# Loading the projection's x in twelve 768-pixel loads through three slots instead of 24 of 384 through six

**Profile.** One profiled execution on the slowest core, in us unless ns is written; L12 is line 12 of the kernel. 1 busy time (PEld: TensorE's weight loads), 2 busy tenths in 40 slices (PEclk: granted clock), 3 DMA queues, 4 the chain that ended last, 5 costly groups with the idle time before them and its releaser, 6 DMA issues.

```text
span 5073.7 us, 93921 instructions
## 1 busy us (share of the span) xinstructions
PE 4487.3 (88%) x39234; PEld 3548.2 (70%) x39234; DVE 3170.5 (62%) x4351; ACT 2234.1 (44%) x2943; POOL 1340.8 (26%) x1068
## 2 busy tenths in 40 slices
PE   8988999899988998899989998999889988677777
PEld 5777777777777677767777777777776778433333
DVE  6746784678556765677467846785677656533333
ACT  3643365336533454336433653365434544333332
POOL 1640055104620263016400551046202630000000
PEclk9998999999999999999999999999999999899999
DMA  7689858995789668985898589967896789599999
GB/s 243 193 244 361 309 173 264 328 362 177 240 281 358 225 217 250 361 288 184 247 371 315 172 260 313 366 188 242 284 357 227 222 257 358 201 427 428 428 427 405
DMA packets 926419, 1465.39 MB, mean 289 GB/s; under 512 B 42384, under 2 KB 784304, under 8 KB 894256
## 3 DMA queue, kind: packets, MB, share of 16 engines
q1 hardware_dynamic: 713360, 977.99, 57.7%
q10 hardware_dynamic: 212640, 481.40, 25.4%
HBM read 975.81 MB, written 445.68 MB: 280 GB/s over the span
## 4 chain that ended last, share of the span: by engine, by line
PE 55%; DMA 24%; DVE 12%; ACT 3%; issue 2%; POOL 2%; SPq 1%; ACTq 1%; DVEq 0%
PE pair L1033 25%; DMA att<-y_dram 10%; PE bank L1064 9%; PE pair L1123 7%; DMA att<-x 5%; DMA vbuf<-v_dram 4%; DMA xs<-v_dram 3%; PE misc L1088 2%; DVE qk L827 2%; PE bank L1171 2%; DVE att L832 2%; PE bank L1133 2%; PE bank L1049 2%; PE pair L1171 2%; PE misc L1142 2%
## 5 line engine op out<-in xcount | busy, mean ns | idle before, releaser
L480 POOL TENSOR_TENSOR xs<-xt,xs 128x512 fp32r<-128x512 f32 x576 | 859.3, 1493 | 2659.3 <-ACT xs L545 2658.3
L1033 PE MATMUL pair<-wv_hi,xs 128*128 128x512 f32 x4608 | 1497.9, 397 | 54.5 <-POOL xs L480 39.6
L1033 PEld LDWEIGHTS pair<-wv_hi,xs 128*128 128x128 f32 x4608 | 868.7, 189 | 266.0 <-POOL xs L480 38.5
L1033 PE MATMUL pair<-wv_lo,xs 128*128 128x512 f32 x2304 | 901.7, 391 | 0.0
L545 ACT CAST xs<-xt 128x512 fp32r<-128x512 f32 x576 | 377.4, 657 | 883.0 <-PE pair L1033 866.9
L767 DVE SCALAR_TENSOR_TENSOR vbuf<-pair,cst,vbuf 128x512 f16<-128x512 f32 x576 | 404.3, 743 | 278.9 <-ACT vbuf L552 278.8
L692 ACT ACTIVATE ytr<-bank,cst 128x512 f16<-128x512 f32 x384 | 261.7, 686 | 612.9 <-PE misc L1142 317.4
L994 DVE TENSOR_SCALAR att<-pair,cst 128x384 f32<-128x384 f32 x384 | 237.2, 618 | 459.2 <-PE pair L1171 459.2
L827 DVE SCALAR_TENSOR_TENSOR qk<-pair,cst,qk 128x768 f32<-128x768 f32 x384 | 389.0, 1015 | 200.9 <-PE pair L1123 200.0
L1064 PE MATMUL bank<-att,wqk 128*128 128x384 f32 x1536 | 502.8, 487 | 8.0 <-DMA att<-x 8.0
L1033 PEld LDWEIGHTS pair<-wv_lo,xs 128*128 128x128 f32 x2304 | 434.9, 189 | 82.5
(11 more groups left out here) (143 smaller groups left out, 6696.9 us busy)
## 6 DMA issues: line engine op xcount, KB each, us to landing
att<-x SPq DMA_DIRECT2D x192, 768.0 KB, 10.1
xt<-x SPq DMA_DIRECT2D x288, 512.0 KB, 4.4
v_dram<-vbuf ACTq DMA_DIRECT2D x288, 512.0 KB, 4.8
qk<-x SPq DMA_DIRECT2D x192, 768.0 KB, 8.9
out<-att ACTq DMA_DIRECT2D x128, 1152.0 KB, 18.7
y_dram<-qk ACTq DMA_DIRECT2D x180, 768.0 KB, 13.9
att<-y_dram SPq DMA_DIRECT2D x120, 1152.0 KB, 18.0
vbuf<-v_dram SPq DMA_DIRECT2D x208, 512.0 KB, 7.6
```

The costliest lines, as they stand in the source:

```text
L480: pool.tensor_tensor(xs[:, q, 1, :, :], xt[:, t % 2, :, q::SUB], xs[:, q, 0, :, :].bitcast(F32), ALU.subtract).then_inc(xs_lo, 1)
L1033: last = nc.tensor.matmul(pair[:, t % 2, q, :], lhs, rhs, start=i == 0, stop=i == len(terms) - 1)
```

**Starting point.**

- median of 3 executions: 5070.77 us (5068.48 to 5072.11)
- the profiled execution's own time: 5075.44 us, span 5073.7 us
- mean granted TensorE clock: 0.973
- TensorE matmul, VectorE, ScalarE busy: 88%, 62%, 44%
- chain that ended last: projection matmuls (L1064): 9% of the span
- chain that ended last: loads `att<-x`: 5%
- loads `att<-x`: 192, 768.0 KB each, median 10.1 us from issue to landing
- packets under 2 KB, all packets: 784304 of 926419
- DMA bytes: 1465.39 MB, mean 289 GB/s

**Computes.**

```python
N, C, H, W = (8, 512, 96, 96)        # CQK = 64
q = jnp.einsum('nchw,oc->nohw', x, wq) + bq[None, :, None, None]
k = jnp.einsum('nchw,oc->nohw', x, wk) + bk[None, :, None, None]
v = jnp.einsum('nchw,oc->nohw', x, wv) + bv[None, :, None, None]
e_row = jnp.einsum('ncyx,ncyi->niyx', q, k)
e_col = jnp.einsum('ncyx,ncix->niyx', q, k)      # its diagonal is set to -1e30
attn = jax.nn.softmax(jnp.concatenate([e_row, e_col], axis=1), axis=1)
a_row, a_col = (attn[:, :w], attn[:, w:])
out = jnp.einsum('niyx,ncyi->ncyx', a_row, v) + jnp.einsum('niyx,ncix->ncyx', a_col, v)
x = gamma * out + x
# then: group covariance (16 channels), (1 - EPS) * cov + EPS * eye, its Cholesky
# factor inverted and applied to x - mean over (N, H, W)
```

**Patch.** Two neighbouring tiles are loaded by one DMA of 768 pixels. The six slots become three of twice the size in the same place, and six semaphores become three. A slot is loaded again when both of its tiles have been read by both engines. TensorE and VectorE still work in tiles of 384 and wait once per pair. The two early loads of `xt` stay behind the twelfth tile.

```diff
+    XS = QS // 2
+    NX = NQ // 2
...
-        xq = att[:, 0, 0:QS * KC * TQ].rearrange("p (u k t) -> p u k t", u=QS, k=KC)
+        xq = att[:, 0, 0:QS * KC * TQ].rearrange("p (u k t) -> p u k t", u=XS, k=KC)
+
+        def xq_tile(t):
+            return xq[:, t // 2 % XS, :, t % 2 * TQ:(t % 2 + 1) * TQ]
...
-                for u in range(QS):
-                    if n > 0 and u == 0:
+                for i in range(NX):
+                    if n > 0 and i == 0:
                         sp.wait_ge(pair_ready, n * PAIR_READY - NG)
-                    sp.dma_start(xq[:, u, :, :], x_px[n, :, :, u * TQ:(u + 1) * TQ]).then_inc(xq_loaded[u], 16)
-
-                for a, b in ((1, 2), (2, NQ // QS)):
-                    for j in range(a, b):
-                        for u in range(QS):
-                            sp.wait_ge(x_seen, n * NQ + j * QS + (u + 1 - QS))
-                            sp.wait_ge(qk_ready, n * NQ + j * QS + (u + 1 - QS))
-                            sp.dma_start(xq[:, u, :, :], x_px[n, :, :, (j * QS + u) * TQ:(j * QS + u + 1) * TQ]).then_inc(xq_loaded[u], 16)
-                    if a == 1:
+                    if i >= XS:
+                        sp.wait_ge(x_seen, n * NQ + 2 * (i - XS) + 2)
+                        sp.wait_ge(qk_ready, n * NQ + 2 * (i - XS) + 2)
+                    sp.dma_start(xq[:, i % XS, :, :], x_px[n, :, :, i * 2 * TQ:(i + 1) * 2 * TQ]).then_inc(xq_loaded[i % XS], 16)
+                    if i == 2 * XS - 1:
                         for t in range(X_AHEAD):
                             load_x(t)
...
-                        dve.wait_ge(xq_loaded[u], n * (NQ // QS * 16) + j * 16 + 16)
-                        nc.vector.tensor_reduce(xmax[:, j * QS + u:j * QS + u + 1], xq[:, u, :, :], AX.XY, ALU.max,
+                        if u % 2 == 0:
+                            dve.wait_ge(xq_loaded[u // 2], n * (NQ // QS * 16) + j * 16 + 16)
+                        nc.vector.tensor_reduce(xmax[:, j * QS + u:j * QS + u + 1], xq_tile(u), AX.XY, ALU.max,
                                                 apply_absolute_value=True).then_inc(x_seen, 1)
...
-                    pe.wait_ge(xq_loaded[u], n * (NQ // QS * 16) + load * 16)
+                    if u % 2 == 0:
+                        pe.wait_ge(xq_loaded[u // 2], n * (NQ // QS * 16) + load * 16)
...
-                        last = nc.tensor.matmul(bank[:, u % 2, 0:TQ], wqk[:, k, :], xq[:, u, k, :], start=k == 0, stop=k == KC - 1)
+                        last = nc.tensor.matmul(bank[:, u % 2, 0:TQ], wqk[:, k, :], xq_tile(u)[:, k, :], start=k == 0, stop=k == KC - 1)
```

More of the change, by code:

```diff
@@ L235, in criss_cross_whitening_kernel @@
         x_loaded = [sem(f"x_loaded{u}") for u in range(2)]
-        xq_loaded = [sem(f"xq_loaded{u}") for u in range(QS)]
+        xq_loaded = [sem(f"xq_loaded{u}") for u in range(XS)]
         xs_hi = sem("xs_hi")
```

**Forecast.** The prediction took TensorE to bound the kernel where the change acts. From 5070.8 us, 8 us won at the start less about 2 us lost at the end gave 5065 us, range 5053 to 5085.

**After the run.** The kernel needs nearly the same time, 0.24% more.

The changed kernel is slower: median 5082.16 us of 20 runs against 5071.15 us of 20 runs of the kernel before, ratio 1.0024 with a 95% interval of 1.0017 to 1.0031. The medians differ by 11 us; the ratio, which is taken over all runs and is not the quotient of the two medians, makes it 12 us.

What follows compares the result with a forecast made beforehand.

Steps and rivals of the forecast that it cites:

- 8 us won at the start of the projection stages: At each stage's start, longer packets give x more of the DMA engines; most of TensorE's 8.0 us waits goes.
- 2 us lost at their end: At each stage's end, VectorE has two 1.75 us reductions, done about 619.1, needed at 619.3 us; about 2 us lost.
- The rival that was named for a slower kernel: At the start, x gains no share against y's stores: 2.1 us lost in seven images, 5086 us; slower had chance 0.21.

**Why the prediction was wrong.**

The prediction was 5065 us, faster by about 6: 8 us won at the start of the projection stages less 2 us lost at their end. Measured was slower by 0.24%, about 12 us, still inside its range of 5053 to 5085 us. Both terms of the sum were mis-sized. The end cost 9.5 us of waits and about 2 us around them instead of 2, and of the 8 us at the start at most 2.5 came.

- **The main cause of the slower kernel is the end of each projection stage.** Before the 23rd of 24 tiles TensorE needs the largest value of the whole image from VectorE. With the last two tiles in one load of 768 pixels, VectorE has 3.4 us of reductions behind the last landing instead of 1.75, and the landing itself comes 1.4 us later after its issue (7.7 instead of 6.3 us on average). TensorE then waited 9.5 us over eight images where it had waited 0.0, and the eight stages grew from 512.6 to 521.8 us. Two runs show the cause from two sides: with only the last pair loaded in two parts again the ratio to the kernel before was 0.9996 (0.9988 to 1.0005), and with all loads of the change but VectorE's last reduction cut from 384 to 24 pixels it was 1.0000 (0.9989 to 1.0010).

- **The first step that failed is the size of this term.** The prediction named it, from the second image before: VectorE done at about 619.1 us, TensorE in need at 619.3, and half a microsecond of later landing paid in each image. It then took 2 us for it. The error was the landing: the sum let the last load land about where it used to, although it carries twice the bytes and starts when the old one started. The last tile of the kernel before landed 6.3 us after its issue; another 768 KB at the 373 GB/s at which x alone moved is up to 2.1 us by division, an estimate that should have been set against the 0.2 us of slack. A load of 768 pixels took 6.4 to 8.6 us. The measured parts add up: VectorE is 1.66 us longer at work behind the landing and the landing 1.44 us later, less the 2.0 us by which VectorE used to be done before TensorE's matmuls of the tile ahead, is 1.1 us in each of eight images, 8.8 us.

- **Most of the late landing was not in any row of before.** With 768 pixels in one load only at the very end, that load landed in 6.7 us on average, 0.4 us later than one tile did, and the kernel lost nothing (ratio 1.0000, 0.9991 to 1.0009). With all twelve loads of 768 pixels it took 7.7 us. About two thirds of this further 1.0 us is the last of the sixteen steps of its semaphore, which came 0.7 to 2.3 us behind the fifteenth in six of eight images. With the same pairs moved in rows of 1,536 bytes it took 6.6 us, and TensorE waited 3.4 us for the maximum instead of 9.5. So both the second reduction and the lateness are needed for the loss; why one step is late stays open.

- **The second step that failed is the gain at the start: the mechanism came, the time did not.** Longer rows should give x a larger part of the DMA engines against the stores of y, so that the fourth and fifth tile come in time. They did. In 13 us before the second image's stage the engines moved 783 packets of x beside 782 of the stores' queue in the kernel before and 651 beside 652 in the changed one, so rows of twice the length raised x from 90 to 148 GB/s. The first six tiles had landed 6.8 us after the stage began, where the sixth had taken 14.0 us before, and six tiles ran without a wait. The Trainium skill, "DMA: Bandwidth & Descriptors", section "Queues, rings and completion order", says that a DMA engine takes turns between its queues packet by packet, a packet there being several descriptors. Turns that go by number and not by bytes let longer rows weigh more, and the equal counts of these traces agree with that. With the same pairs but rows of 1,536 bytes, moved in twice as many loads, TensorE's waits for x were 22.0 us instead of 5.5 and the ratio rose to 1.0046 (1.0033 to 1.0059).

  But the forecast booked nearly all of the 8.0 us of waits as won. In this trace 2.5 us were, and even that is within what differs from trace to trace: the three kernels with long rows from the start waited 5.5, 7.9 and 5.8 us before these matmuls, the two with single tiles there 8.0 and 5.0 us. With the loss at the end removed, in either way, the time was that of the kernel before; 8 us less would be a ratio of 0.9984, which lies outside both intervals. The wait moved from the fourth and fifth tile to the seventh, which was now loaded 5.4 us into the stage instead of 2.8, when both tiles of its place had been read, and landed at 16.6 us, 0.97 us after TensorE came to it. The trace of the kernel before already held that limit: its seventh tile landed 16.1 us into the stage, and six tiles without a wait bring TensorE there at about 15.6.

- **The rival that was named for a slower kernel did not happen, though its bound came near.** It held that x would gain nothing against the stores and that 15 us would be lost at the start. The kernel with pairs in rows of 1,536 bytes shows what that would have been: its eight stages took 542.0 us instead of 521.8, so this is just what the longer rows prevent.

- **The sum with measured terms.** From the two traces, waits at the start: -2.5 us, no larger than the spread just told. Wait for the maximum: +9.5 us. The rest of the 9.2 us by which the stages grew, about 2.2 us, is 1.5 us of one tile at half clock behind the longest wait, and small steps around the transpose, which used to run under the matmuls of the tile before. The whole kernel's 12 us, from the ratio, has an interval of 9 to 16 us.

**What to carry to other kernels.**

When loads are merged, look at the last one before a point that needs all of them: the consumers' work behind the last landing doubles and the landing itself can move out (here by 0.4 us when only the last load was merged, by 1.4 us when all were), while the load can't start earlier, since its place is released as a whole. Compare this with the slack of the engine that is waiting at that point, image by image, before booking a gain at the start. If large loads pay elsewhere, cut only the last one; here they paid nowhere, and cutting the last one brought back the old time and no more.

A gain by earlier data is worth what is left when the release of the next place is followed through one turn of the ring; here the wait that vanished at the fourth and fifth tile reappeared at the seventh.

**What the runs showed of the hardware.**

- A wait of TensorE can cost more than its length. Behind the 2.08 us wait in the third image the granted clock was 0.50, the lower of its two levels (1.2 of 2.4 GHz), for 3.4 us, and a tile took 4.33 us instead of 2.8. A wait of 2.05 us in the sixth image, in the kernel that loads the last two tiles singly again, brought no such fall. With pairs of short rows such a fall came in six of eight images, each time for 3.4 us soon after the waits at the start, and the matmuls of the projection were busy 513.8 us instead of 502.8.
- Two loads of the same size, issued at the same point of the stage in two images (47.9 and 47.7 us after its start), landed 6.4 and 8.6 us after their issue, with the difference in one of sixteen steps of the semaphore.
- Two queues with work at the same time moved the same number of packets in 13 us, 783 and 782 with rows of 1,536 bytes for x, 651 and 652 with rows of 3,072, beside stores in rows of 6,144 bytes. x had 90 GB/s in the first case and 148 in the second.
- Doubling the rows of x from 1,536 to 3,072 bytes brought the first six tiles in 7.2 us earlier (6.8 instead of 14.0 us into the second image's stage) while stores of 6,144-byte rows used the same engines; the total rate there was 414 to 425 GB/s over twelve slices, and 397 to 425 over the first ten before.
